# Squared norms of q: one square in SBUF and products with a column of ones in place of transposes and eight squares in banks

## The edit

q's squares are taken once for a step by one ScalarE instruction (4 heads, 2 sequences, 128 tokens: 1024 elements of each partition) into a new SBUF tensor `qsq`, late in the pass that builds the step. In the next pass TensorE sums them over the partitions with eight products whose moving operand is one column of ones, four into a bank for each sequence. The eight squares in banks and the small ScalarE instruction that formed `eps8` from their sums are replaced by two small instructions that form `eps8` from the bank, one for each sequence; both now wait for `var_done` of the step before.

```diff
-FILL = ["k", "v", "q0", "T0", "G", "T1", "K", "q1", "q2", ...]
+FILL = ["k", "v", "q0", "N0", "G", "N1", "K", "q1", "q2", ...]
...
-                "T": [(qss_done, chain, b + 1)], ...
+                "N": [(eps_done, chain, b + 1)], ...
...
-                def turn_q(b):
-                    bank = claim(f"T{b}", chain, build)
-                    silu_done.wait(pe, chain, 3)
+                def sum_q(b):
+                    bank = claim(f"N{b}", chain, build)
+                    qsq_done.wait(pe, chain, 1)
                     for h in range(GRP):
-                        last = pe.transpose(bank[:, h * P:(h + 1) * P], qT[p][:, h, b], ident)
-                    last.then_inc(q_turned.sem, 1)
+                        last = mm(bank[:, h:h + 1], lhsT=qsq[:, h, b], rhs=ones[:, 0:1], start=True, stop=True)
+                    last.then_inc(q_summed.sem, 1)
...
+            def square_q(step):
+                silu_done.wait(act, step, 3)
+                q_summed.wait(act, step - 1, 2)
+                fn(qsq[:], qT[step % 2], ACT.Square).then_inc(qsq_done.sem, 1)
...
                 tanh(qT[0][:, 2:4], 4, 2, 0)
+                square_q(0)
...
-                def square_q(b):
-                    q_turned.wait(act, chain, b + 1)
-                    eps_done.wait(act, last_step, 1)
-                    bank = fill[FILL.index(f"T{b}") % 3]
-                    for h in range(GRP):
-                        last = fn(bank[:, h * P:(h + 1) * P], bank[:, h * P:(h + 1) * P], ACT.Square, accum_out=qss[:, b, h:h + 1])
-                    last.then_inc(qss_done.sem, 1)
+                def keep_eps(b):
+                    q_summed.wait(act, chain, b + 1)
+                    var_done.wait(act, last_step, 1)
+                    fn(eps8[:, b * GRP:(b + 1) * GRP], fill[FILL.index(f"N{b}") % 3][:, 0:GRP], ACT.Copy,
+                       scale=4 * EPS_O * D, bias=EPS_K * 4 * EPS_O * D).then_inc(eps_done.sem, 1)
...
                 if run:
-                    square_q(0)
+                    keep_eps(0)
                     copy_ht(0)
                 if build is not None:
                     keep_gram(build)
                 if run:
                     copy_hn(1)
-                    square_q(1)
-                    qss_done.wait(act, chain, 2)
-                    var_done.wait(act, last_step, 1)
-                    fn(eps8[:], qss[:].rearrange("p b h -> p (b h)"), ACT.Copy, scale=4 * EPS_O * D, bias=EPS_K * 4 * EPS_O * D)\
-                        .then_inc(eps_done.sem, 1)
+                    keep_eps(1)
...
                 if build is not None:
+                    square_q(build)
                     exp_rows(build, 1)
```

More of the change, by code:

```diff
@@ L58 @@
 MASKED = -1e30
-FILL = ["k", "v", "q0", "T0", "G", "T1", "K", "q1", "q2", "q3", "QK0", "QK1", "KS0", "KS1", "O0", "g0", "g1", "V"]
+FILL = ["k", "v", "q0", "N0", "G", "N1", "K", "q1", "q2", "q3", "QK0", "QK1", "KS0", "KS1", "O0", "g0", "g1", "V"]
 BUILD = {"k", "v", "q0", "q1", "q2", "q3", "G", "K", "V"}
@@ L67 @@
                         ("q3", 2), ("q2", 3), ("q3", 3)]
-CHAIN = {"T0", "T1", "QK0", "QK1", "KS0", "KS1", "g0", "g1"}
+CHAIN = {"N0", "N1", "QK0", "QK1", "KS0", "KS1", "g0", "g1"}
 CH = ["k", "v", "q0", "q1", "q2", "q3"]
@@ L194, in build_program @@
         eps8 = sb("eps8", GRP * B)
-        qss = sb("qss", B, GRP)
+        qsq = sb("qsq", GRP, B, P)
         ssum = sb("ssum", 2, B, GRP)
@@ L280, in build_program @@
             sig(n, 1) for n in ("w_hi_done", "w_lo_done", "wg_hi_done", "wg_lo_done"))
-        proj_ready, k_turned, v_turned, gram_ready, q_turned, spread_ready = (
-            sig("proj_ready", 6), sig("k_turned", 1, LAST_C), sig("v_turned", 1), sig("gram_ready", 1), sig("q_turned", 2),
+        proj_ready, k_turned, v_turned, gram_ready, q_summed, spread_ready = (
+            sig("proj_ready", 6), sig("k_turned", 1, LAST_C), sig("v_turned", 1), sig("gram_ready", 1), sig("q_summed", 2),
             sig("spread_ready", 2))
@@ L293, in build_program @@
             sig("tap0_done", 6), sig("tanh_done", 3), sig("ktok_done", 1, LAST_C), sig("coef_done", 2))
-        qss_done, dexp_done, gtanh_done, hn_copied, ht_done = (
-            sig("qss_done", 2), sig("dexp_done", 2), sig("gtanh_done", 2), sig("hn_copied", 3), sig("ht_done", 2))
+        qsq_done, dexp_done, gtanh_done, hn_copied, ht_done = (
+            sig("qsq_done", 1), sig("dexp_done", 2), sig("gtanh_done", 2), sig("hn_copied", 3), sig("ht_done", 2))
         dl_done, qs_done, ot_done, osq_done = sig("dl_done", 2), sig("qs_done", 2, FIRST_C), sig("ot_done", 2), sig("osq_done", 2)
@@ L303, in build_program @@
         eps_done, w_done, tts_done, pt_done = (
-            sig("eps_done", 1), sig("w_done", 6), sig("tts_done", 2), sig("pt_done", 2))
+            sig("eps_done", 2), sig("w_done", 6), sig("tts_done", 2), sig("pt_done", 2))
         z_prod, z_done = sig("z_prod", B * BLK), sig("z_done", B * BLK)
@@ L323, in consumed @@
                 "QK": [(pt_done, chain, b + 1)],
-                "T": [(qss_done, chain, b + 1)], "K": [(ktok_done, build, 1)], "V": [(v_done, build, 1)],
+                "N": [(eps_done, chain, b + 1)], "K": [(ktok_done, build, 1)], "V": [(v_done, build, 1)],
                 "G": [(gm_done, build, 2)],
@@ L658, in emit @@
                 if run:
-                    turn_q(0)
+                    sum_q(0)
                     join_h(0)
@@ L669, in emit @@
                 if run:
-                    turn_q(1)
+                    sum_q(1)
                 if build is not None and keeps_state(build):
@@ L1042, in emit @@
                     qs_ready.wait(act, build - 2, 2)
-                    q_turned.wait(act, (build - 2), 2)
+                    q_summed.wait(act, (build - 2), 2)
                     tanh(kvT[bp_][:], 0, 2, build)
                 if run:
-                    square_q(0)
+                    keep_eps(0)
                     copy_ht(0)
@@ L1239, in add_eps @@
                 osq_done.wait(dve, step, 2)
-                eps_done.wait(dve, step, 1)
+                eps_done.wait(dve, step, 2)
                 rs_done.wait(dve, step - 1, 1)
```

## What the kernel has to compute

```python
def _l2norm(x, eps=1e-06):
    return x * jax.lax.rsqrt(jnp.sum(x * x, axis=-1, keepdims=True) + eps)
...
q = _l2norm(q) * DK ** (-0.5)
k = _l2norm(k)
...
def step(Sstate, inp):
    q_t, k_t, v_t, a_t, b_t = inp
    Sstate = Sstate * a_t[..., None, None]
    v_pred = jnp.einsum('bhk,bhkv->bhv', k_t, Sstate)
    delta = (v_t - v_pred) * b_t[..., None]
    Sstate = Sstate + jnp.einsum('bhk,bhv->bhkv', k_t, delta)
    o_t = jnp.einsum('bhk,bhkv->bhv', q_t, Sstate)
    return (Sstate, o_t)
...
o = o * jax.lax.rsqrt(jnp.mean(o * o, axis=-1, keepdims=True) + EPS) * out_norm_w
```

## Baseline

| | |
|---|---|
| median of three runs | 626.44 us |
| profiled execution, its own time | 625.44 us |
| span in its profile | 623.6 us |
| TensorE busy | 575.4 us (92%) |
| VectorE busy | 529.0 us (85%) |
| ScalarE busy | 443.7 us (71%) |
| GpSimd busy | 307.1 us (49%) |
| chain that ended last, by engine | PE 51%, DVE 35%, ACT 5%, issue 4% |

### Its profile

One profiled execution on the slowest core, in us unless ns is written; L12 is line 12 of the kernel. 1 busy time (PEld: TensorE's weight loads), 2 busy tenths in 40 slices (PEclk: granted clock), 3 DMA queues, 4 the chain that ended last, 5 costly groups with the idle time before them and its releaser, 6 DMA issues.

```text
span 623.6 us, 15536 instructions
## 1 busy us (share of the span) xinstructions
PE 575.4 (92%) x5073; PEld 475.1 (76%) x5073; DVE 529.0 (85%) x2040; ACT 443.7 (71%) x1526; POOL 307.1 (49%) x376
## 2 busy tenths in 40 slices
PE   6567899999999999999999999999999987999995
PEld 6556778787878787878787878787878764999995
DVE  3898999999989999989899999998999977546554
ACT  3447698988786989887869898868698895552331
POOL 2535453836474548364745483657454531243332
PEclk9878999999999999999999999999999997999998
DMA  7332020102120201021302010101010140000000
GB/s 235 129 71 73 2 66 10 30 14 67 26 66 11 69 9 32 10 69 24 68 11 73 5 36 7 25 19 40 6 36 6 22 190 1 1 2 17 2 19 34
DMA packets 15536, 25.43 MB, mean 41 GB/s; under 512 B 4704, under 2 KB 9184, under 8 KB 15072
## 3 DMA queue, kind: packets, MB, share of 16 engines
q1 hardware_dynamic: 15456, 24.44, 14.2%
HBM read 21.75 MB, written 1.11 MB: 37 GB/s over the span
## 4 chain that ended last, share of the span: by engine, by line
PE 51%; DVE 35%; ACT 5%; issue 4%; DMA 2%; POOL 1%; SPq 0%; POOLq 0%; DVEq 0%; ACTq 0%
PE bank L505 7%; DVE conv L1269 6%; DVE zprod L1307 6%; PE bank L827 6%; DVE zsub L1311 5%; PE bank L701 4%; PE bank L524 4%; PE bank L843 3%; PE bank L640 3%; DVE qT L1276 3%; PE bank L745 3%; DVE R L1392 3%; PE bank L708 2%; ACT bank L1018 2%; DVE gated L1425 2%
## 5 line engine op out<-in xcount | busy, mean ns | idle before, releaser
L1269 DVE SCALAR_TENSOR_TENSOR conv<-bank,w_conv,conv 128x256 f32<-128x256 f32 x288 | 125.2, 479 | 15.1 <-ACT conv L887 13.1
L1665 POOL TENSOR_TENSOR HF<-zsub,cst 128x256 f32<-128x256 f32 x32 | 22.4, 721 | 157.0 <-DVE zsub L1311 148.9
L1307 DVE TENSOR_TENSOR zprod<-sub,zsub 128x20 f32<-128x20 f32 (+15 forms) x512 | 76.3, 191 | 0.0
L1311 DVE TENSOR_REDUCE zsub<-zprod 128x4 f32<-128x20 f32 (+15 forms) x512 | 74.8, 189 | 0.0
L887 ACT ACTIVATE conv<-bank,w_conv 128x256 f32<-128x256 f32 x96 | 44.5, 469 | 36.5 <-PE bank L505 29.1
L505 PE MATMUL bank<-xb_hi,w_hi 128*128 128x262 f32 x192 | 64.2, 334 | 5.8 <-ACT bank L1018 4.9
L524 PE MATMUL bank<-wo,OT 128*128 128x256 f32 x256 | 61.6, 385 | 0.0
L505 PE MATMUL bank<-xb_lo,w_hi 128*128 128x262 f32 x192 | 56.2, 293 | 0.0
L505 PE MATMUL bank<-xb_hi,w_lo 128*128 128x262 f32 x192 | 55.8, 291 | 0.0
L1640 POOL TENSOR_TENSOR HT<-HF,DT 128x512 f32<-128x512 f32 x32 | 40.1, 1272 | 30.4 <-ACT HF L1009 27.0
L1600 POOL TENSOR_TENSOR sub<-coef 128x256 f32<-128x256 f32 (+1 forms) x64 | 54.0, 863 | 0.0
(11 more groups left out here) (178 smaller groups left out, 1828.9 us busy)
## 6 DMA issues: line engine op xcount, KB each, us to landing
DT<-cum_rows SPq DMA_DIRECT2D x16, 512.0 KB, 5.0
w_raw<-wqkvT SPq DMA_DIRECT2D x3, 768.0 KB, 4.7
wg_raw<-wgT SPq DMA_DIRECT2D x4, 512.0 KB, 3.9
wo<-owT SPq DMA_DIRECT2D x4, 512.0 KB, 4.1
gx<-gram SPq DMA_DIRECT2D x16, 64.0 KB, 2.1
x_res<-xtok SPq DMA_DIRECT2D x2, 512.0 KB, 6.0
ff_all<-wgateT SPq DMA_DIRECT2D x1, 1024.0 KB, 4.8
ff_all<-wupT SPq DMA_DIRECT2D x1, 1024.0 KB, 6.8
```

What stands on the lines that cost most here:

```text
L1269: stt(out=conv[:, m], in0=view[:, :, HALO - i:XW - i], scalar=w_conv[:, bj * TILES + m, TAPS - 1 - i:TAPS - i], in1=conv[:, m], op0=ALU.mu ...
L1307: tt(out=zprod[:, b, :, 0:t + 1], in0=sub[:, b, :, t, 0:t + 1], in1=zsub[:, b, :, 0:t + 1], op=ALU.mult).then_inc(z_prod.sem, 1)
L1311: nc.vector.tensor_reduce(zsub[:, b, :, t + 1], zprod[:, b, :, 0:t + 1], AX.X, ALU.add)\
```

## Timing with the edit

Slower: a run takes 2.1% more time than it did.

The changed kernel took 638.0 us, the median of six runs (637.0 to 642.3), against 626.3 us for the kernel before in the same comparison; the ratio is 1.0209, 95% interval 1.0184 to 1.0234. It is slower, outside the range of the prediction and on the other side of the kernel before.

A forecast was written before the change was run, and what follows sets the result against it. VectorE and TensorE were taken to bound a pass in turn. 15 passes of 0.35 us give 5.3, less 1.0 at the start, plus a little in the last pass: 4.4 us gained, 622.0 us, range 616.5 to 627.5.

The forecast's parts named there:

- Without the wait for the squares TensorE starts q2 0.65 us sooner, and the longer products leave 0.35 us of it in each pass: Ahead of the q2 projection on TensorE: 0.65 us sooner, less 0.3 us for longer products, 0.35 us gained in 15 passes.
- The 0.65 us: On TensorE before q2: how much sooner q2 could start with the last six pieces of the squares removed from ScalarE.
- The 0.3 us for the longer products: On TensorE before q2: extra time of four one-column products, 0.97 us, over four transposes, 0.66 us.
- the 0.97 us of the prediction: On TensorE: time for four one-column products, each two instructions, at line 721's cadence of 0.12 us an instruction.
- ScalarE's new wait for VectorE's sum holds its copy of the Gram matrix by 0.3 to 0.4 us, and VectorE's idle time takes that up: First sequence's keep_eps on ScalarE waits, holding the Gram copy 0.3 to 0.4 us; VectorE's 0.43 us idle before its taps absorbs it.
- The new square adds 1 us at the start: On ScalarE: the 1.05 us square falls into idle time at pass ends, except at the start, adding about 1 us.
- The strongest way to the other side: Held Gram copy outlasts VectorE's idle time, products gain nothing: 0.15 us lost in 15 passes, 1 us at start, 629.7 us.
- the 0.95 us of the work removed: On ScalarE before q2: the last six pieces of the squares, 0.95 us, removed from the chain.

## Looking back

### Why the prediction was wrong

**The main cause is TensorE's clock.** The new products have one moving column each. With them TensorE's clock falls to half in passes where it had stayed full, and the mean granted clock went from 0.975 to 0.947 of full speed in the profiled execution (0.951 to 0.954 in the others). In the profiled one that is about 68 us at half clock in place of 31. Given 128 columns each in place of one, in an otherwise equal kernel, they left the clock full in all middle passes, and the kernel took 630.2 us in place of 638.0; the ratio to the kernel before went from 1.0209 (1.0184 to 1.0234) to 1.0087 (1.0065 to 1.0109). That is 1.22 of the 2.09 points lost, won back by products that stream more and are a little longer. With transposes in place of these products another 0.46 points went (1.0041), and 0.41 stayed. The step that failed is one the prediction did not take: it priced the products by their cadence at full clock and carried the full clock over from the kernel before.

The Trainium skill, TensorE: Matmul & The Clock Gate, section What's actually happening, says that half clock is the resting state and that TensorE's own activity releases it, and names the two levels. The trace agrees on the two levels: between two changes of the clock every stretch shows 1.00 or 0.50. The same page's HAM oscillation — how this bites in real kernels puts the falls down to gaps in which TensorE idles. By that rule the clock would have stayed full in all middle passes, where four passes without a fall took as long as before. It doesn't hold here: TensorE was busy for 4.00 of the 4.00 us before the fall at 275.7 us, and likewise before two of the three others; before the one at 432.7 us it idled for 0.27 us.

**Without the wait for the squares TensorE starts q2 0.65 us sooner, and the longer products leave 0.35 us of it in each pass**: mis-sized, and the second step that failed. In a pass at full clock the q2 projection started 10.09 us after the pass's first output on VectorE against 10.22 us before, and four passes took 124.41 us against 124.35: nothing. The 0.65 us were too much: ahead of q2 TensorE had stood idle for 0.50 us in the pass from which it was worked out. In the whole span of the kernel before its products waited 4.9 us there, never for more than 0.5 us at a time (us in total, times, longest):

```profile
PE bank L505 <- ACT bank L1018: 4.9, 12, 0.5
```

The 0.3 us for the longer products were too little. Four take 0.79 to 0.82 us (four transposes 0.66), so the 0.97 us of the prediction was too long, but it charged one group where there are two on the chain, and together they put the work behind them off by 0.42 us. From before these groups to VectorE's next piece the chain runs on TensorE for 16.4 us on end, so what ScalarE no longer held up was TensorE's own to fill. With transposes put back over the new squares, four passes took 123.76 us: the freed squares are worth 0.15 us a pass, and the products' length takes that back. In whole runs that edit moved the time from 630.2 us (with 128-column products) to 628.1 us.

**ScalarE's new wait for VectorE's sum holds its copy of the Gram matrix by 0.3 to 0.4 us, and VectorE's idle time takes that up**: right in its mechanism. In the pass at full clock the copy started 7.72 us after the first output, before 7.20 us. VectorE's taps behind it started at 10.79 us without idle time, before at 10.81 us with 0.43 us of it. The wait is the smaller part of the delay: with two tensors for q's epsilon, used in turn, ScalarE no longer waited for that sum (29.9 us in all), and the copy still started at 7.54 us. That edit won no time: the kernel with 128-column products took 630.5 us with it and 630.2 us without.

**The new square adds 1 us at the start**: too small. The square did run there for 1.06 us ahead of the taps. With the transposes put back, the second Gram transfer still came 2.3 us later than before (47.97 against 45.66 us) and the next pass was 1.45 us longer. Of the 2.3 us, 0.85 us had arisen when TensorE reached the transposes of the squares; the other 1.5 us arose behind them, in products that ran at half clock until 50.3 us, before until 42.6 us.

**The strongest way to the other side**, 629.7 us, was that the held Gram copy outlasts VectorE's idle time while the products gain nothing. The products did gain nothing, but the copy was taken up, and neither was what made the change slow. The range, which ended at 627.5 us, left the clock out.

### What to carry to other kernels

Price an instruction on TensorE by what it does to the clock as well as by its length. Here four products with one moving column took 0.79 us and four with 128 columns 0.89 us, and with the narrow ones a busy TensorE lost half its clock in four of 13 passes; the wider product was the cheaper one. Before time is taken off an engine that others wait for, read how long the waiting engine stands idle (0.50 us here, not the 0.95 us of the work removed), and which engine takes over the chain: here TensorE did, for 16.4 us on end.

### What the runs showed of the hardware that was not expected

- The clock fell with TensorE busy for 4.00 of 4.00 us before it. In the changed kernel it fell four times in the middle passes (once with 0.27 us of idle time in those 4 us), each time at the second group of one-column products; one such fall cost a pass 1.5 us (32.68 and 32.65 us against 31.16).
- One-column products of 32-bit floats with 128 x 128 stationary data take 0.79 us for four (eight instructions, 0.10 us each). With 128 columns the same four take 0.89 us, and four transposes of 128 x 128 take 0.66 us.
- The clock's history at the start matters for the time. At the start of the second pass the kernel before left half clock at 42.6 us, the changed one at 53.9 us, and its transfers from there on came 2.9, 6.1 and 8.7 us late (48.56, 83.54 and 118.15 us against 45.66, 77.43 and 109.47). With 128-column products half clock ended there at 47.8 us, with transposes at 50.3 us.
